# Final sum of two output halves: loads, VectorE additions and stores in place of four accumulating transfers

**Profiler page.** The page is one execution under the profiler, slowest core; times in us unless marked ns, Lnnn a source line. Parts: engine busy times, 40 slices in busy tenths (PEclk is TensorE's granted clock), DMA queues, the critical chain, the costliest instruction groups (busy, mean ns, idle before and its releaser), DMA issues.

```text
span 1543.1 us, 30231 instructions
## 1 busy us (share of the span) xinstructions
PE 1401.4 (91%) x10516; PEld 1211.9 (79%) x10516; DVE 777.7 (50%) x1928; ACT 643.6 (42%) x1314; POOL 832.7 (54%) x1049
## 2 busy tenths in 40 slices
PE   6999999975999999999999999879999989999990
PEld 5888888864777788888888887768988888888880
DVE  5777777741375756666666655732322222222320
ACT  1555555551322333333333332205655555555550
POOL 4444444412445545555555534335888888888872
PEclk8999999986999899999999999989999999999995
DMA  7532232206010111111110011413455444445557
GB/s 283 173 126 88 92 95 95 88 15 252 0 35 21 28 28 28 29 28 28 27 28 24 18 24 24 132 35 66 84 84 84 84 84 85 83 83 83 84 81 120
DMA packets 74939, 113.88 MB, mean 74 GB/s; under 512 B 15249, under 2 KB 59922, under 8 KB 74066
## 3 DMA queue, kind: packets, MB, share of 16 engines
q0 software_dynamic: 36000, 42.36, 16.7%
q1 hardware_dynamic: 34226, 65.99, 14.0%
q10 hardware_dynamic: 4608, 4.20, 0.8%
HBM read 75.80 MB, written 40.90 MB: 76 GB/s over the span
## 4 chain that ended last, share of the span: by engine, by line
PE 53%; DMA 28%; DVE 6%; issue 5%; POOL 4%; ACT 2%; SPq 1%; POOLq 0%; DVEq 0%; ACTq 0%
PE ps L1541 16%; PE ps L1534 16%; DMA odd_out<-o_w,slot_rows 13%; DMA out<-o_w,slot_rows 13%; PE ps L1420 5%; PE ps L1440 3%; PE ps L1487 2%; PE ps L1503 2%; PE ps L1451 2%; PE ps L1476 2%; PE ps L1583 1%; PE ps L1527 1%; PE ps L1464 1%; DMA recs_dram<-recs 1%; POOL recs_dram L815 1%
## 5 line engine op out<-in xcount | busy, mean ns | idle before, releaser
L1669 PE MATMUL ps<-fc_w 128*128 128x128 f32 x2304 | 280.9, 275 | 2.0 <-ACT fc_w L1007 2.0
L1669 PEld LDWEIGHTS ps<-fc_w 128*128 128x128 f32 x2304 | 268.7, 192 | 2.3 <-issue 2.2
L1385 DVE TENSOR_TENSOR uv_w<-uv_w,ps 128x256 f32<-128x256 f32 x144 | 60.7, 421 | 320.6 <-ACT uv_w L1015 318.3
L843 POOL DMA_INDIRECT fc_w<-xm_dram,slot_rows x144 | 141.6, 984 | 63.5 <-issue 40.6
L1007 ACT ACTIVATE fc_w<-expert_gu 128x1024 f32 x144 | 152.2, 1057 | 51.2 <-issue 51.2
L748 POOL TENSOR_TENSOR b_var<-b_mv,eps_col 128x2 f32<-128x2 f32 x48 | 9.9, 207 | 286.4 <-DVE b_mv L1149 211.6
L815 POOL DMA_INDIRECT recs_dram<-recs x128 | 128.9, 1007 | 60.4 <-issue 46.2
L1686 PE MATMUL ps<-expert_d,uv_w 128*128 x576 | 148.3, 380 | 0.2 <-DVE uv_w L1385 0.2
L1541 PE MATMUL ps<-work,sh_gu 128*128 128x256 f32 x512 | 119.8, 395 | 10.0 <-DVE work L1226 9.2
L857 POOL DMA_INDIRECT out<-o_w,slot_rows x72 | 114.3, 1588 | 24.4 <-issue 21.4
L857 POOL DMA_INDIRECT odd_out<-o_w,slot_rows x72 | 114.3, 1587 | 23.8 <-issue 21.7
(11 more groups left out here) (207 smaller groups left out, 2646.5 us busy)
## 6 DMA issues: line engine op xcount, KB each, us to landing
expert_gu<-in_x SPq DMA_DIRECT2D x32, 384.0 KB, 3.1
expert_gu<-in_xT SPq DMA_DIRECT2D x32, 384.0 KB, 3.0
h_dram<-work ACTq DMA_DIRECT2D x32, 128.0 KB, 1.7
work<-h_dram SPq DMA_DIRECT2D x32, 128.0 KB, 2.8
out<-work SPq DMA_DIRECT2D x32, 128.0 KB, 2.4
xm_dram<-work SPq DMA_DIRECT2D x32, 128.0 KB, 2.4
odd_out<-work SPq DMA_DIRECT2D x32, 128.0 KB, 2.4
expert_d<-in_expert_d SPq DMA_DIRECT2D x1, 4096.0 KB, 16.2
```

Of the source, the lines that this page charges most:

```text
L843: pool.indirect_dma_start(xg[:, j % G, :], None, xm_dram, bass.IndirectOffsetOnAxis(ap=slot_rows[:, t:t + 1], axis=0)).then_inc(gathered[j ...
L1385: dve.tensor_tensor(hT[:, j % G].rearrange("p k t -> p (k t)"), act_g[:, j % G, :], ps[:, b, FE:2 * FE], ALU.mult).then_inc(d_read["gu"], 1)
L1669: ins = pe.matmul(ps[:, b, c * P:(c + 1) * P], w_now[:, j % 2, k, c * P:(c + 1) * P], xgT[:, j % G, k, :], start=(k == 0), stop=(k == KD - 1))
```

**Timings so far.**

| what | value |
|---|---|
| median of three executions | 1540.67 us (1540.34 to 1541.45) |
| the profiled execution's own time | 1544.8 us |
| its span in the trace | 1543.1 us |
| TensorE busy | 1401.4 us (91%) |
| VectorE busy | 777.7 us (50%) |
| ScalarE busy | 643.6 us (42%) |
| GpSimd busy | 832.7 us (54%) |
| DMA read from and written to HBM | 75.80 MB, 40.90 MB |

**Reference program.**

```python
h = _L0_tok_ref(x, ...)
h = h + _L0_attn_ref(_layernorm(h), ...)
h = h + _L0_ffn_ref(_layernorm(h), ...)
h = h + _L1_attn_ref(_layernorm(h), ...)
h = h + _L1_ffn_ref(_layernorm(h), ...)

def _L1_ffn_ref(hidden_states, ...):
    x = hidden_states.reshape(-1, D)
    topk_idx, tw = _route(x, router_w, bias)
    combine = (jax.nn.one_hot(topk_idx, E, dtype=tw.dtype) * tw[..., None]).sum(1)
    h = jnp.einsum('td,edf->etf', x, gate_w)
    u = jnp.einsum('td,edf->etf', x, up_w)
    y = jnp.einsum('etf,efd->etd', jax.nn.silu(h) * u, down_w)
    routed = jnp.einsum('etd,te->td', y, combine)
    sh = jax.nn.silu(x @ sh_gate_w) * (x @ sh_up_w) @ sh_down_w
    return (routed + sh).reshape(hidden_states.shape)
```

**Patch.** The final sum goes through SBUF, in eight steps of 512 rows. The sync engine loads the rows of both arrays into the space of the expert weights `expert_gu` (4 KB for each partition and array), VectorE adds them in place, and ScalarE's queue stores the sum to `out`. The loads report on three semaphores, for steps 0 to 2, 3 to 5 and 6 to 7; VectorE waits for the whole group of a step. The first load waits, as the first accumulating transfer did, for all scatters.

```diff
-COMBINE = 4
+WIDE = 4
+SUM_STEPS = TOKENS // (P * WIDE)
+SUM_ENDS = (3, 6, 8)
+SUM_PART = [sum(n >= e for e in SUM_ENDS) for n in range(SUM_STEPS)]
...
+        in_sum = Shelf(expert_gu[:].rearrange("p e k n -> p (e k n)"))
+        even_part = in_sum.take([P, SUM_STEPS, WIDE * DIM])
+        odd_part = in_sum.take([P, SUM_STEPS, WIDE * DIM])
...
-        combined = sem("combined")
+        halves_in = [sem(f"halves_in{j}") for j in range(len(SUM_ENDS))]
+        summed = sem("summed")
+        sum_stored = sem("sum_stored")
...
+            sp.wait_ge(d_written["down"], SLOT_TILES)
+            for k in range(G):
+                sp.wait_ge(added[k], 16 * SLOT_TILES // G)
+            for n in range(SUM_STEPS):
+                rows = slice(n * P * WIDE, (n + 1) * P * WIDE)
+                for part, src in ((even_part, out), (odd_part, odd_out)):
+                    sp.dma_start(part[:, n, :], src[rows, :].rearrange("(p q) d -> p (q d)", q=WIDE)
+                                 ).then_inc(halves_in[SUM_PART[n]], 16)
+            sp.wait_ge(sum_stored, 16 * SUM_STEPS)
...
             for k in range(G):
                 pool.wait_ge(added[k], 16 * SLOT_TILES // G)
-            for k in range(COMBINE):
-                rows = slice(k * (TOKENS // COMBINE), (k + 1) * (TOKENS // COMBINE))
-                pool.dma_start(out[rows, :], odd_out[rows, :], accum_op=ALU.add,
-                               max_dma_last_dim=4 * DIM).then_inc(combined, 16)
-            pool.wait_ge(combined, 16 * COMBINE)
...
+            for n in range(SUM_STEPS):
+                act.wait_ge(summed, n + 1)
+                act.dma_start(out[n * P * WIDE:(n + 1) * P * WIDE, :].rearrange("(p q) d -> p (q d)", q=WIDE),
+                              even_part[:, n, :]).then_inc(sum_stored, 16)
+            act.wait_ge(sum_stored, 16 * SUM_STEPS)
...
+            for n in range(SUM_STEPS):
+                dve.wait_ge(halves_in[SUM_PART[n]], 32 * SUM_PART.count(SUM_PART[n]))
+                dve.tensor_tensor(even_part[:, n, :], even_part[:, n, :], odd_part[:, n, :], ALU.add
+                                  ).then_inc(summed, 1)
```

**Effect.** New time over old: 1.0034, so close to no change.

The changed kernel takes 1544.80 us (median of six executions, 1541.99 to 1550.46) against 1540.51 us before (six, 1538.59 to 1541.45). The ratio is 1.0034, with a 95% interval of 1.0018 to 1.0049: slower by a third of a per cent, 4.3 us by the medians. The profiled execution was one of the longer ones, 1550.46 us with a span of 1548.7 us. Its last scatter landed 1.54 us later than the one of before, in a part of the kernel that the change leaves alone. In the traces of the two kernels and of five of the experiments, which all share that part, it landed anywhere from 1507.2 to 1514.0 us.

A forecast was written before the change was run, and what follows sets the result against it. The final sum behind the last scatter, all on the path, was taken to set the end: 2 + 31 + 3 + 4 = 40 us against 30.7 us, 9 us more, giving 1549.5 us, range 1543 to 1555.

The forecast's parts named there:

- Where the change acts: Behind the last scatter at 1512.44 us: the final sum alone, 30.7 us, sets the end; nothing hides behind other work.
- Transfer time: Final sum's loads and stores: 12.6 MB through the same DMA engines in 29 to 34 us, 31 taken.
- The start: Before the new sum's transfers: about 2 us of issue and first latency.
- The end: From the last byte to the kernel's end: 3 to 5 us, as before or a little less; 4 in the sum.
- The sum: Whole piece behind the last scatter: 2 + 31 + 3 + 4 = 40 us against 30.7 us, 9 us more.
- The other side of the bet: Final sum: loads in after 19 us, stores not slowing them, end 2 us; about 28 us, kernel 1538 us; faster: 0.13.

**Why the prediction was right in direction and about double in size.**

**The main cause of the outcome.** The new sum sends three times the bytes, 12.6 MB instead of 4.19 MB as the profile counts a queue's traffic, through the same DMA engines at about twice the rate (416 to 424 GB/s in its full slices, 196 GB/s before), with nothing else running beside it. First to last byte it takes 32.8 us instead of 22.2 us. With the eight stores alone left out, a third of the bytes, the kernel took 1535.09 us instead of 1544.80 us, 9.7 us less, and first to last byte took 21.7 us instead of 32.8: 10 us for 4.19 MB at 420 GB/s and about 1 us below that rate. So it is the bytes that are paid for. Against the 10.6 us that the transfers grew by stand 2.6 us from a quicker start and 4.0 us from a shorter end. The piece behind the last scatter grew from 30.7 to 34.7 us, and the kernel from 1540.51 to 1544.80 us. Why the old transfers ran at 196 GB/s stays open.

**Where the change acts: right.** The forecast said that everything behind the last scatter is on the path and nothing else moves. Leaving the old sum out took 23.1 us off (1517.15 us), less than the 30.7 us of its piece, since GpSimd's exit stays behind the scatters; and the growth of the tail in the trace, 4.0 us, accounts for the 4.3 us measured.

**Transfer time: right in sum.** The forecast had 12.6 MB in 29 to 34 us, 31 taken, from full slices of an early load at 385 to 443 GB/s, and 3 us without traffic while the last additions run. (By these rates it is 28.4 to 32.7 us; the range was a little wider and later.) Measured: 32.8 us, a hole of about 1 us in it. So the sum of both was right to 1.2 us, but one part was too short and the other too long. Stores of older steps filled most of what I had counted as idle; the first slices ran below the full rate, and so did three slices behind the first store (282 to 357 GB/s). The additions took 1.22 us each, as the row of another addition of the same size had said (1224 ns).

The Trainium skill, HBM Reference, "Specifications (TRN2)", puts the effective share of a core at about 358 GB/s and a core that streams alone at about 425 GB/s, bounded by its 16 DMA engines. By the second figure 12.6 MB are an estimated 29.6 us. The trace of this kernel, which runs on one core of the chip, agrees with the second figure: 416 to 424 GB/s in full slices.

**The start: a little too long.** I took 2 us for issue and first latency. The sync engine's first load was issued 0.08 us after the last scatter had landed, and bytes flowed after 1.0 us.

**The end: the step that failed.** I took 3 to 5 us behind the last byte, "as before or a little less", as if it were a property of every program's end. Measured: 0.9 us. Before, GpSimd waited for the last transfer and then ran a DRAIN of 4.04 us; after the change GpSimd is through with its own scatters at the start of the sum, and its DRAIN of 6.11 us runs from 1514.3 us, under the loads. Two runs show it. With one added wait, by which GpSimd too waited for the stores, the changed kernel took 1550.29 us, 5.5 us more, and the DRAIN stood from 1546.8 us at the very end. That is 0.8 us from my forecast of 1549.5 us: in its mechanism I had costed this kernel, not the one that ran. The closeness is luck in part, as its end behind the last byte took 6.9 us where I had 4, and its start and transfers 33.3 us where I had 36. And with the old sum left out GpSimd's DRAIN of 6.11 us was there all the same. The view that shows it, the rows of the block's end, lay in the trace of the kernel before; I read "5 us without traffic" and asked no further who stood there.

**The sum.** 2 + 31 + 3 + 4 = 40 us was forecast, 1.0 + 32.8 + 0.9 = 34.7 us came. Of the 5.3 us between them 3.1 are the end, 1.0 the start, 1.2 the transfers with their hole. So +9 us became +4.

**The other side of the bet.** The case for a faster kernel, about 1538 us, needed loads that are in after 19 us, with stores beside them that do not slow them. The loads were in 29.1 us after the first was issued, and still after 23.0 us with the stores left out, so both halves of the condition failed. Its other condition, an end of 2 us instead of 5, did come true, with 0.9 us.

**A second theory of mine fell.** I held that GpSimd's exit can run under any transfer, so that the kernel before should gain 4 to 5 us if the sync engine, in place of GpSimd, waited for the old transfers. The time stayed (ratio 0.9994, 0.9982 to 1.0006): GpSimd's DRAIN began at 1509.7 us and lasted 26.9 us, past the landing of its own queue's transfers. What the change gained at the end it gained by taking both from GpSimd: the last wait, and the last transfers. Why the DRAIN lasts 4 to 6 us with none of its transfers left was not tried.

**What to carry to other kernels.**

A sum of two DRAM arrays through SBUF moves three times the bytes of one accumulating transfer; where it stands alone it pays only if three times the bytes at the new rate take less than the old transfer and what is saved at the start and the end (here 32.8 us against 22.2 + 6.6 = 28.8 us). So count bytes over the full slices' rate first, then the start and the end apart. Time without traffic behind the last byte has an owner: look at which engine's DRAIN ends last in the rows of the block's end. In this kernel that was GpSimd's, and it was out of the way once GpSimd had neither the last wait nor the last transfers.

**What the runs showed of the hardware.**

- GpSimd's closing DRAIN took 6.114 us in four kernels where the scatters were its last transfers (the changed one, and those with an added wait, without stores and without a sum), although its wait before it had been 32 us longer in one of them. It took 4.036 us after four direct transfers, accumulating or plain, and 0.148 us after the plain copies whose last transfer was issued 9.68 us behind the third. With its own transfers still in flight it took 26.9 us. The sync engine's DRAIN took 0.013 us. What sets GpSimd's was not found.
- Accumulating transfers from DRAM to DRAM went in packets of 1 KB at 196 GB/s; the same call without the addition went mostly in packets of 4 KB at about 310 GB/s. The profile counts 75.80 MB read from and 40.90 MB written to HBM with either kind, and 71.61 and 36.70 MB with the four transfers left out, so about 4.2 MB each way. The changed kernel shows 80.00 and 40.90 MB: counted at HBM the new sum moves 12.6 MB against 8.4, half as much again and not three times as much.
- Loads from two DRAM arrays and stores to one of them, on two hardware queues at once, kept 408 to 429 GB/s together in most slices, no more than the loads alone (416 to 423 GB/s). Behind the first store three slices fell to between 279 and 357 GB/s, in both kernels that have the stores.
